# A four-layer graph network: edge blocks ordered in groups of four neighbours, and the last four blocks' node work done in step

### What does this kernel compute?

```python
edge_index = jnp.stack([src, dst])                      # 6250 nodes, 256 features; dst sorted
h = relu(layernorm(x)); x = x + L0(h, edge_index, ...)  # 8-head softmax over a node's edges, then Wo, BN, FF, BN
h = relu(layernorm(x)); x = x + L1(h, edge_attr_32, edge_weight, edge_index, ...)
h = relu(layernorm(x)); x = x + L2(h, edge_index, edge_attr_128, ...)
h = relu(layernorm(x)); x = x + L3(h, edge_index, W, b)
# L1: h = (h @ W_n2m.T + b_n2m) @ W_lin1.T
#     agg = segment_sum(h[src] * filter(edge), dst)
#     return (agg @ W_lin2.T + b_lin2) @ W_m2n.T
# L2: a = exp(a - m[dst]); out = segment_sum(a / denom[dst] * xj, dst); return relu(out)
# L3: agg = segment_sum((h @ W)[src] * dinv[src] * dinv[dst], dst); return relu(agg + b)
```

### What was edited?

The order of the blocks is now by groups of four neighbours: the key of a block is the sum of the tiles of its group, and block 48 keeps its own count, so it comes first. LAG goes from 8 to 14: the node work inside the loops starts six batches later and covers 45 blocks, with ranks 0 to 44. The last four (TAIL, ranks 45 to 48) are done behind the loops. In e1 and e2 two new classes do them in step: each operation is issued for all four blocks before the next one, each block in its own PSUM bank and in its own part of a buffer that the loop has left. In e3 the code is as before, now for four blocks, and the wait for earlier stores of the output is no longer made for the last blocks. What the diff leaves out: the loops on TensorE in `pe_rows` (the same operations, each for four blocks), the views of the buffers, and `act_rows`, `dve_rows` and `sp_stores` of GatTail, which are like those of FilterTail without the aggregate, its linear part and the square root.

```diff
-LAG = 8
+LAG = 14
+NEAR = 4
 EARLY = 16
 COEF_STEPS = 5
 IN_LOOP = (BATCHES - LAG) // 2
+ASIDE = NB // NEAR * NEAR
+TAIL = range(IN_LOOP, NB)
...
-                    now = step(v.scalar_tensor_tensor(size_key[:, :], length[:, :], 64.0, block_of[:, 0:NB], ALU.mult, ALU.add))
+                    near_by = length[:, 0:ASIDE].rearrange("p (s c) -> p s c", c=NEAR)
+                    now = step(v.tensor_reduce(size[:, 0:ASIDE // NEAR], near_by, AX_X, ALU.add))
+                    v.scalar_tensor_tensor(size_key[:, ASIDE:], length[:, ASIDE:], 64.0, block_of[:, ASIDE:NB], ALU.mult, ALU.add)
+                    dve.wait_ge(idx_dve, now)
+                    now = step(v.scalar_tensor_tensor(size_key[:, 0:ASIDE].rearrange("p (s c) -> p s c", c=NEAR),
+                                                      size[:, 0:ASIDE // NEAR].unsqueeze(2).broadcast_to([P, ASIDE // NEAR, NEAR]), 64.0,
+                                                      block_of[:, 0:ASIDE].rearrange("p (s c) -> p s c", c=NEAR), ALU.mult, ALU.add))
...
-                            k, end = IN_LOOP - 1, NB - 1
-                            b, b_end = load_ranked(ACT_ENGINE, k), load_ranked(ACT_ENGINE, end)
-                            node.act_part(act, end, b_end)
+                            k = IN_LOOP - 1
+                            b, lasts = load_ranked(ACT_ENGINE, k), [load_ranked(ACT_ENGINE, m) for m in TAIL]
+                            tail.act_parts(act, lasts)
                             node.act_norm(act, k, b)
                             node.act_keep(act, k)
                             node.act_own(act, k, b)
-                            node.act_norm(act, end, b_end)
-                            node.act_keep(act, end)
-                            node.act_own(act, end, b_end)
+                            tail.act_rows(act, lasts)
...
-                            k, end = IN_LOOP - 1, NB - 1
-                            b, b_end = load_ranked(DVE_ENGINE, k), load_ranked(DVE_ENGINE, end)
-                            node.dve_share(dve, end, b_end, added, BATCHES)
+                            k = IN_LOOP - 1
+                            b, lasts = load_ranked(DVE_ENGINE, k), [load_ranked(DVE_ENGINE, m) for m in TAIL]
+                            tail.dve_shares(dve, lasts, added)
                             node.dve_refine(dve, k, 2)
                             node.dve_coefs(dve, k)
-                            node.dve_add(dve, end, b_end)
-                            node.dve_stats(dve, end, b_end)
-                            node.dve_aggregate(dve, end)
-                            node.dve_guess(dve, end)
-                            node.dve_refine(dve, end, 0)
-                            node.dve_refine(dve, end, 1)
+                            tail.dve_adds(dve, lasts)
                             node.dve_row(dve, k, b)
-                            node.dve_refine(dve, end, 2)
-                            node.dve_coefs(dve, end)
-                            node.dve_row(dve, end, b_end)
+                            tail.dve_norms(dve)
+                            tail.dve_rows(dve, lasts)
...
+                            lasts = [load_ranked(ACT_ENGINE, k) for k in TAIL]
+                            tail.act_takes(act, lasts, added)
                             node.act_store(act, IN_LOOP - 1)
-                            for k in range(IN_LOOP, NB):
-                                b = load_ranked(ACT_ENGINE, k)
-                                node.act_take(act, k, b, added, BATCHES)
-                                node.act_keep_sums(act, k)
-                                node.act_bias(act, k)
-                                node.act_root(act, k)
-                                node.act_norm(act, k, b)
-                                node.act_keep(act, k)
-                                node.act_store(act, k)
+                            tail.act_rows(act, lasts)
...
-                dve.sem_inc(self.out_done, 32)
                 nc.vector.tensor_copy(banks[:, 7, D:2 * D], gcn_bias[:, :]).then_inc(self.bias_ready, 1)
                 dve.wait_ge(self.bias_ready, 1)
 
             def dve_scale(self, dve, k, b, added, j):
                 dve.wait_ge(added, steps_before(j) + 4)
+                if k:
+                    dve.wait_ge(self.updated, k)
                 nc.vector.scalar_tensor_tensor(banks[:, 7, 0:D], acc[:, bass.ds(b, 1), 0:D].squeeze(1), dinv[:, bass.ds(b, 1)], banks[:, 7, D:2 * D],
                                                ALU.mult, ALU.add).then_inc(self.part_ready, 1)
 
             def dve_add(self, dve, k, b):
                 dve.wait_ge(self.part_ready, k + 1)
-                dve.wait_ge(self.out_done, 32 * k + 32)
+                if k:
+                    dve.wait_ge(self.out_done, 32 * min(k, IN_LOOP))
...
+        class FilterTail:
...
+            def act_takes(self, act, lasts, added):
+                act.wait_ge(added, REAL + 4)
+                act.sem_inc(carriers, 1)
+                for i, b in enumerate(lasts):
+                    nc.scalar.copy(self.agg[:, i, :], acc[:, bass.ds(b, 1), 0:FILTERS].squeeze(1)).then_inc(self.node.agg_ready, 1)
...
+            def act_rows(self, act, lasts):
+                node = self.node
+                for i, k in enumerate(TAIL):
+                    act.wait_ge(node.turned, k + 1)
+                    act.sem_inc(carriers, 1)
+                    nc.scalar.copy(self.aggT[:, i, :], self.banks_of[i][:, 0:P]).then_inc(node.aggT_ready, 1)
+                for i, k in enumerate(TAIL):
+                    act.wait_ge(node.lin_psum, k + 1)
+                    act.sem_inc(carriers, 1)
+                    nc.scalar.activation(self.lin[:, i, :], self.banks_of[i][:, P:2 * P], ACT.Identity, bias=col("b_lin2")).then_inc(node.lin_ready, 1)
+                act.wait_ge(node.agg_ready, NB)
+                act.sem_inc(carriers, 1)
+                for i, b in enumerate(lasts):
+                    nc.scalar.activation(acc[:, bass.ds(b, 1), 0:FILTERS].squeeze(1), self.agg[:, i, :], ACT.Copy, scale=0.0).then_inc(node.cleared, 1)
+                act.wait_ge(node.steps, 3 * IN_LOOP + 2 * len(TAIL))
+                act.sem_inc(carriers, 1)
+                nc.scalar.activation(self.norm[:, 0, :], self.mean_var[:, :, 1], ACT.Sqrt, bias=eps[:, 0:1]).then_inc(node.root, 1)
+                act.wait_ge(node.coefs, IN_LOOP + 1)
+                act.sem_inc(carriers, 1)
+                for i, b in enumerate(lasts):
+                    nc.scalar.activation(self.h[:, i, :], of_node(X, b), ACT.Relu, bias=self.norm[:, 2, i:i + 1], scale=self.norm[:, 1, i:i + 1]).then_inc(node.h_ready, 1)
+                for i, k in enumerate(TAIL):
+                    act.wait_ge(node.h_turned, k + 2)
+                    act.sem_inc(carriers, 1)
+                    nc.scalar.copy(self.hT[:, i, :], self.banks_of[i][:, 0:D]).then_inc(node.hT_ready, 1)
+                for i, k in enumerate(TAIL):
+                    act.wait_ge(node.row_ready, k + 2)
+                    act.sem_inc(carriers, 1)
+                    nc.scalar.dma_start(node_rows(table2, lasts[i]), self.row[:, i, :]).then_inc(node.stored, 16)
...
+            def dve_rows(self, dve, lasts):
+                v, node, n = nc.vector, self.node, len(TAIL)
+                for i, (k, b) in enumerate(zip(TAIL, lasts)):
+                    dve.wait_ge(node.to_node, k + 1)
+                    at = of_node(X, b)
+                    v.tensor_tensor(at, at, self.banks_of[i][:, 2 * P:2 * P + D], ALU.add).then_inc(node.updated, 1)
+                done = 3 * IN_LOOP
+                for i, (k, b) in enumerate(zip(TAIL, lasts)):
+                    dve.wait_ge(node.updated, k + 1)
+                    dve.sem_inc(carriers, 1)
+                    v.bn_stats(self.stats[:, i, :], of_node(X, b)).then_inc(node.steps, 1)
+                for i in range(n):
+                    dve.wait_ge(node.steps, done + i + 1)
+                    dve.sem_inc(carriers, 1)
+                    v.bn_aggr(self.mean_var[:, i, :], self.stats[:, i, :]).then_inc(node.steps, 1)
+                dve.wait_ge(node.root, IN_LOOP + 1)
+                v.reciprocal(self.norm[:, 1, :], self.norm[:, 0, :]).then_inc(node.steps, 1)
+                dve.wait_ge(node.steps, done + 2 * n + 1)
+                v.scalar_tensor_tensor(self.norm[:, 2, :], self.mean_var[:, :, 0], -1.0, self.norm[:, 1, :], ALU.mult, ALU.mult).then_inc(node.coefs, 1)
+                for i, k in enumerate(TAIL):
+                    dve.wait_ge(node.product, k + 1)
+                    v.tensor_tensor(self.row[:, i, :], self.banks_of[i][:, 0:ROW2], node.bias[:, :], ALU.add).then_inc(node.row_ready, 1)
...
+                for i, k in enumerate(TAIL):
+                    pe.wait_ge(node.hT_ready, k + 1)
+                    pe.sem_inc(carriers, 1)
+                    for f in range(2):
```

(120 more changed lines are left out.)

32 lines of the change are left out of this document (added).

### What did one profiled run look like?

How to read it: one execution, slowest core, us unless ns; L and a number is a source line. 1 busy time by engine, 2 the same in 40 slices (tenths; PEclk the granted TensorE clock), 3 DMA queues, 4 the chain that set the end, 5 groups by cost and what they waited for, 6 DMA issues and landing times. The chain is left out here.

```text
span 4823.2 us, 67869 instructions
## 1 busy us (share of the span) xinstructions
PE 3434.1 (71%) x13714; PEld 2498.0 (52%) x13714; DVE 3348.1 (69%) x9601; ACT 2019.6 (42%) x5849; POOL 3202.5 (66%) x3425
## 2 busy tenths in 40 slices
PE   8878877788798666666666588888888555555555
PEld 5555555565654555555555355555555344444444
DVE  7799999999833677777777477777777444444444
ACT  2466666666543423333333466666666000000000
POOL 1477777777200377777777577777777577777776
PEclk9887788767899878888888677777777777777777
DMA  3355555555300444444444244444444233333333
GB/s 117 89 139 136 140 138 138 139 138 139 91 16 3 118 119 127 125 127 127 126 126 108 78 110 114 113 114 113 114 114 112 78 112 112 112 112 112 112 112 103
DMA packets 345411, 539.66 MB, mean 112 GB/s; under 512 B 75656, under 2 KB 237483, under 8 KB 345035
## 3 DMA queue, kind: packets, MB, share of 16 engines
q0 software_dynamic: 146080, 385.23, 29.8%
q1 hardware_dynamic: 191467, 142.70, 10.7%
q10 hardware_dynamic: 7488, 7.72, 0.5%
HBM read 505.27 MB, written 30.07 MB: 111 GB/s over the span
## 5 line engine op out<-in xcount | busy, mean ns | idle before, releaser
L760 POOL DMA_INDIRECT e_rows<-table,src_idx x2490 | 2355.4, 946 | 1078.4 <-issue 608.8
L852 DVE TENSOR_TENSOR acc<-acc,banks 128x273 f32 (+3 forms) x3320 | 1294.0, 390 | 880.7 <-PE banks L841 668.6
L841 PE MATMUL banks<-e_rows,e_hot 128*128 128x128 f32 (+1 forms) x3320 | 885.7, 418 | 501.9 <-DMA e_rows<-table,src_idx 464.9
L841 PEld LDWEIGHTS banks<-e_rows,e_hot 128*128 128x128 f32 x3320 | 718.7, 250 | 661.1 <-DMA e_rows<-table,src_idx 507.0
L760 POOL DMA_INDIRECT edge_rows<-table,src_idx x830 | 796.9, 960 | 255.5 <-issue 188.0
L841 PE MATMUL banks<-edge_rows,e_hot 128*128 128x273 f32 x1660 | 698.5, 550 | 17.7 <-DVE edge_rows L1301 16.8
L841 PE MATMUL banks<-e_rows,e_weighted_hot 128*128 128x257 f32 x1660 | 650.8, 525 | 14.1 <-ACT e_weighted_hot L1004 13.5
L968 ACT ACTIVATE e_apart<-const,dst_loc 128x128 bf16<-128x128 f32 x1664 | 506.0, 389 | 16.3 <-PEq L538 9.1
L841 PEld LDWEIGHTS banks<-e_rows,e_weighted_hot 128*128 128x128 f32 x1660 | 371.0, 252 | 106.9 <-issue 28.4
L841 PEld LDWEIGHTS banks<-edge_rows,e_hot 128*128 128x128 f32 x1660 | 371.7, 255 | 103.8 <-DVE edge_rows L1301 21.1
L1004 ACT ACTIVATE e_weighted_hot<-e_hot,e_weight 128x128 f32<-128x128 f32 x832 | 254.4, 388 | 9.8 <-issue 1.1
(11 more groups left out here) (314 smaller groups left out, 4956.3 us busy)
## 6 DMA issues: line engine op xcount, KB each, us to landing
e_edge_in<-in_edge_attr SPq DMA_DIRECT2D x830, 80.0 KB
e_rows<-table,src_idx POOLq DMA_INDIRECT x2490, 2.8
e_node_rows<-node_line SPq DMA_DIRECT2D x104, 256.0 KB, 3.6
edge_rows<-table,src_idx POOLq DMA_INDIRECT x830
table<-n_row SPq DMA_DIRECT2D x49, 132.0 KB, 1.7
table<-fn_row ACTq DMA_DIRECT2D x49, 129.0 KB
X<-in_x SPq DMA_DIRECT2D x1, 6272.0 KB
values<-table SPq DMA_DIRECT2D x49, 128.0 KB, 2.1
```

Of the source, the lines that this page charges most:

```text
L760: nc.gpsimd.indirect_dma_start(out=rows[:, u, q, 0:width], out_offset=None, in_=table, in_offset=bass.IndirectOffsetOnAxis(ap=at, axis=0)) ...
L841: ins = nc.tensor.matmul(sums.area(t), onehot, rows, start=True, stop=True)
L852: nc.vector.tensor_tensor(at, at, sums.area(j * G + q), ALU.add).then_inc(added, 1)
```

### What were the times without the change?

| | |
|---|---|
| time, median of 3 runs | 4826.03 us (4823.65 to 4828.24) |
| profiled execution, own time | 4825.02 us |
| its span in the trace | 4823.2 us |
| TensorE / VectorE / ScalarE / GpSimd busy | 71% / 69% / 42% / 66% |
| mean granted TensorE clock | 0.787 |
| first gather of e2, of e3 | 2695.57 us, 3773.19 us |
| GpSimd idle before these two | 32.96 us, 38.03 us |

### Did it help?

The edit hardly moved the run time (+0.45%).

The changed kernel takes 4849.28 us (median of 8 runs, 4843.69 to 4851.13) against 4825.87 us for the kernel before (8 runs, 4822.92 to 4830.65): 1.0045 times as long, 95% interval 1.0034 to 1.0056. That is 23.4 us slower. The profiled execution took 4851.19 us by its own time, with a span of 4849.4 us, so the two traces lie 26.2 us apart.

The account below looks back on a forecast made before the run. It took GpSimd's gathers to bound the loops, with work behind each last gather wholly on the path. From 4826 us, +9 behind e1, +12 behind e2 and +5 in e3 made 4852; it predicted 4851 us, range 4838 to 4861.

Parts of the forecast that it names:

- the loops would give nothing back: Loops e1 to e3: GpSimd's gathers set the pace, some 1035 us a loop, so moving node work out frees engines not limiting.
- the order by groups would cost nothing: In the loops: the reordering changes neither the number of gathers nor that of tile sums.
- the setup's further operation: In the setup: one more dependent operation, costing under 1 us.
- the forecast was +9: Behind loop e1: four blocks in step instead of one cost net about +9 us, the earlier copy counted.
- node sums, statistics and aggregation: Behind e1, on VectorE: this work for four blocks instead of one costs +3 us.
- The earlier aggregate copies: Behind e1: the aggregate copy starts earlier, for about 2 us back.
- bound by TensorE at half clock, 3 x 2.06 = +6: Behind e1: products of 2.06 us each cost +6 us; the same form and +6 behind e2.
- the forecast was +12: Behind e2: products +6, register loads, shares and parts +2, adds, statistics, norms and refinement order +4; about +12 us.
- part of +4: Behind e2: four adds, statistics and norms, with the joint refinement issued behind the row of block 44, cost +4 us.
- the forecast was +5: At the end of e3: scale, add, waits and two stores for each more block, 3 x 1.6 = +5 us.
- two stores issued by SyncE in turn: 3 x 1.6: End of e3: each more block costs a 0.49 us scale, a like add, waits and two stores, in all +5 us.
- The rival by which the time would have ended on the other side: Loops shrink, giving 18 us back; TensorE at full clock halves products, tails add 10: 4818 us; over 0.2% faster: 0.06.

### Why was the prediction right?

The change made the kernel slower by 23.4 us, because it leaves four blocks' node work instead of one behind each of three loops, where nothing else runs. This is shown: with the same new code, and the old order of blocks in both, four blocks behind the loops took 4848.0 us and one block took 4826.1 us; with four blocks and the old order the time was that of the changed kernel. The 21.9 us between the first two are far more than the some 6 us by which medians of nearly equal kernels were seen to differ here. The new code by itself is not free behind the second of the three loops, e2 (2.3 us more with one block), but gives as much back behind the first, e1 (2.2 us less).

- That the loops would give nothing back, because GpSimd's gathers set their pace, was right. The three loops took 1.0 us more in all, and GpSimd was busy 151.2 to 151.3 us of 200 in the stretches compared, and in the same proportion (90.75 of 120) where no node work ran.
- That the order by groups would cost nothing was right: taken out, it left 4848.0 us against 4849.3, within the scatter. That the setup's further operation would cost under 1 us agrees with the traces but can't be read from them exactly: the first gather of e1 came 0.9 us later than before, and in the other traces with the same setup it came between 3.0 us sooner and 2.1 us later than in the changed kernel's.
- Behind e1 the forecast was +9, and +5.4 was measured. The joints were sized well: copies and bias 1.5 forecast, 1.6 measured; node sums, statistics and aggregation 3 and 3.1; norm and copies 1 and 0.6. The earlier aggregate copies gave 3.1 back instead of 2. The term that was mis-sized is the products, "bound by TensorE at half clock, 3 x 2.06 = +6": three more cost 3.6 us. About 1.0 us of the difference is that products in a row follow each other after 1.72 us at half clock, less than the 2.06 us that one takes alone; about 1.5 us is that the granted clock rose from 0.50 to 0.99 while the 16 passes ran back to back (the row sums came 1.72, 1.10 and 0.88 us apart).
- Behind e2 the forecast was +12, and +9.7 was measured: products +3.0 instead of +6 for the same reasons; from the shares to the norm activation +3.7; ahead of the shares +2.4, of it 1.2 for three more register loads; from the norm activation to the products +0.6. Some of the 9.7 us is scatter: in five other traces with the same operations behind e2 GpSimd's idle time was 46.0 to 46.2 us and not 47.8, which makes the difference about 8. The forecast counted the refinement issued behind the row of block 44 as part of +4. That order of issue is worth about 1 us: with the joint norms issued ahead of that row, the way from the shares to the next gather took 21.6 us instead of 22.3 to 23.0.
- At the end of e3 the forecast was +5, and +9.1 was measured. The term that was mis-sized is "two stores issued by SyncE in turn: 3 x 1.6": it priced VectorE's two operations and the issue, and left out the transfers. A block's output goes out as 106 and 22 rows and takes 2.9 us to move, at 45 GB/s, so each further block costs 3.0 us. With one store of 128 rows, which moves in some 0.5 us, the end came 7.5 us behind the first scale instead of 14.9, and 7.8 with the register loads left as they were; loading ahead alone gave 13.5 and a second queue 13.4. Not all of these 7 us are part of the 9.1 that were added, because the one block of the kernel before pays for its slow store as well. An estimate from the traces: with a 128-row store one block alone would end some 3.5 us behind its scale (its transfer is over 2.7 us behind it, and the span ended 0.8 us behind the last transfer), so with such stores three more blocks cost some 4 us, near the +5 of the forecast; the other 5 of the 9.1 us are the form of the store.

The errors of the tails, 3.6 and 2.3 us too much and 4.1 too little, nearly cancel; the total, 4851 us forecast and 4849.3 measured, is better than its parts. That the total came out within 2 us is partly luck. The mechanism was right, and two prices were off: that of the products, for their overlap and their clock, and that of the output stores.

The rival by which the time would have ended on the other side, with node work holding the gathers back in the loops, did not happen. Its other half did, in part: TensorE came to full clock behind the loops, for the last two or so of the four products.

What doing the blocks in step is worth was not part of the sum: with four blocks one after the other in e1 and e2 the kernel took 4888.5 us, so the form of the new code saves 39 us of a cost that the larger LAG makes. It makes four blocks cost 5.4 us more than one in e1, where one after the other costs 35. Part of the 5.4 is the earlier start of the aggregate copies, which one block gets too: with the same new code on both sides, four blocks cost 7.5 us more than one behind e1 and 5.8 us more behind e2.

The Trainium skill, page "DMA: Bandwidth & Descriptors", section "Why a DMA increments its semaphore by 16 and not by 1", says that a transfer is spread over the largest number of engines, at most 16, that divides its outer dimension: by that a store of 106 rows uses 2 engines, of 22 rows 11, of 128 rows all 16. The traces agree with it as far as they go: in the stretches of the slow stores' traffic in which by this only 106 rows at a time were moving, the DMA share was 0.14 to 0.15 of 16 engines at 48 to 50 GB/s; during a 128-row store it was 0.70 to 0.77 at 238 to 260 GB/s. The same page of the Trainium skill says in its section "Rules for kernel authors" that spreading DMAs over several issuing engines adds no bandwidth; the run with two queues agrees (49 to 55 GB/s over three us against 50 to 54 with one, 13.4 us against 13.5).

### What carries over to other kernels?

Work that is moved out of a loop into its tail costs its whole chain there, while it saves only what the loop's slowest engine had to do for it; read that engine's busy time with and without the work first. In a tail, price each joint of a chain in step separately (the operations that must all be done before one is released), and look at the transfers as well as at their issue: a store that is fast enough hidden in a loop can set the end when several stand in a row. Where a tail can't be avoided, doing several blocks in step is worth most where the chain of one block has few operations that could already overlap with the next: 11.8 us for each further block came down to 2.5 in e1, and 6.0 to 1.9 in e2. That the difference between the two loops comes from this overlap was read from the order of the code and not tested by itself.

### What did the hardware show that was not expected?

- Output stores split into 106 and 22 rows moved at 45 to 50 GB/s with no other transfers running, whichever queue issued them; stores of 128 rows moved at about 250 GB/s.
- At half clock a product of four passes took 2.06 us alone, and 1.72 us from one to the next in a row.
- The granted TensorE clock rose from 0.50 (1.2 GHz) to 0.99 (2.4 GHz) in the middle of a tail's products, once four blocks' passes followed each other; one block's four passes behind e1 ran wholly at 0.50.
- Register loads in a tail show as idle time with "issue" as its end: 0.69 us for two and 1.88 us for five on VectorE. That the loads are the cause was read from the code, and from 0.69 us returning where the new code has one block and two loads; no run changed the loads alone.
